# Row sums from a column of ones, and the low part of E on GpSimd

**Trace summary.** One profiled execution on the slowest core, in us unless ns is written; L12 is line 12 of the kernel. 1 busy time (PEld: TensorE's weight loads), 2 busy tenths in 40 slices (PEclk: granted clock), 3 DMA queues, 4 the chain that ended last, 5 costly groups with the idle time before them and its releaser, 6 DMA issues. The chain is left out here.

```text
span 1002.7 us, 18364 instructions
## 1 busy us (share of the span) xinstructions
PE 950.5 (95%) x4490; PEld 782.4 (78%) x4490; DVE 864.0 (86%) x1702; ACT 691.0 (69%) x1266; POOL 499.8 (50%) x547
## 2 busy tenths in 40 slices
PE   4889999999999989999999999999999999999993
PEld 3668888888888768888788788788878878878873
DVE  5488888888888978799799889979979989997986
ACT  6767666666663658776767777777777777777751
POOL 1233233223322657565656656656656665656661
PEclk9999999999999999999999999999999999999997
DMA  9999989888873344543344333333323334232421
GB/s 334 320 346 301 362 259 282 267 278 268 271 220 121 105 147 185 200 137 119 141 166 148 110 117 123 112 137 109 138 99 132 114 111 140 102 141 107 146 67 49
DMA packets 54042, 176.37 MB, mean 176 GB/s; under 512 B 6354, under 2 KB 20466, under 8 KB 45170
## 3 DMA queue, kind: packets, MB, share of 16 engines
q1 hardware_dynamic: 54002, 175.94, 52.2%
HBM read 159.12 MB, written 16.79 MB: 175 GB/s over the span
## 5 line engine op out<-in xcount | busy, mean ns | idle before, releaser
L519 POOL TENSOR_TENSOR acc<-acc,em 128x512 f32<-128x512 f32 x184 | 271.6, 1476 | 182.6 <-DVE w L956 82.4
L1103 PE MATMUL bank<-X,af 128*128 128x512 f32 x1024 | 261.0, 404 | 5.6 <-DVE X L744 4.8
L902 DVE TENSOR_TENSOR elo<-em,ehi 128x512 fp32r<-128x512 f32 x256 | 260.7, 1019 | 0.0
L893 DVE SCALAR_TENSOR_TENSOR em<-bank,qsr,af 128x512 f32<-128x512 f32 x256 | 190.6, 744 | 56.5 <-ACT bank L655 53.6
L1103 PEld LDWEIGHTS bank<-X,af 128*128 128x128 f32 x1024 | 187.9, 191 | 43.4 <-issue 5.6
L655 ACT ACTIVATE bank<-slB,nsr 128x512 f32 (+1 forms) x256 | 175.1, 684 | 53.8 <-DVE em L893 51.6
L651 ACT ACTIVATE af<-adjw 128x512 fp32r (+1 forms) x256 | 161.0, 629 | 65.6 <-PE bank L1194 61.5
L1193 PE MATMUL bank<-af,xs 128*128 128x512 f32 x512 | 202.2, 395 | 2.6 <-DVE otA_lo L911 2.6
L1204 PE MATMUL bank<-ehi,xs 128*128 128x512 f32 x512 | 201.7, 394 | 3.0 <-ACT ehi L664 2.6
L1205 PE MATMUL bank<-ehi,xs 128*128 128x512 f32 x512 | 200.7, 392 | 0.0
L1194 PE MATMUL bank<-af,xs 128*128 128x512 f32 x512 | 200.2, 391 | 0.0
(11 more groups left out here) (97 smaller groups left out, 1044.4 us busy)
## 6 DMA issues: line engine op xcount, KB each, us to landing
raw<-in_adj_dram SPq DMA_DIRECT2D x128, 512.0 KB, 5.1
xs<-x_parts SPq DMA_DIRECT2D x64, 1024.0 KB, 4.8
x_parts<-x1p SPq DMA_DIRECT2D x32, 256.0 KB, 5.7
xe<-x_parts SPq DMA_DIRECT2D x32, 256.0 KB, 3.6
X_in<-in_x_dram SPq DMA_DIRECT2D x8, 512.0 KB, 8.7
xres<-in_x_dram SPq DMA_DIRECT2D x32, 128.0 KB, 4.0
adj_spill<-adjw SPq DMA_DIRECT2D x2, 2048.0 KB, 8.5
adjw<-adj_spill SPq DMA_DIRECT2D x2, 2048.0 KB, 9.7
```

What stands on the lines that cost most here:

```text
L519: pool.tensor_tensor(acc[:, :], acc[:, :], em[:, k % EM_SLOTS, :], ALU.add).then_inc(s_rs, 1)
L893: dve.scalar_tensor_tensor(out=em[:, k % EM_SLOTS, :], in0=e1x[:, :], scalar=qsr[:, col:col + 1], in1=af[:, k % AF_SLOTS, :].bitcast(F32), ...
L902: dve.tensor_tensor(elo[:, (k - 1) % EH_SLOTS, :], em[:, (k - 1) % EM_SLOTS, :], ehi[:, (k - 1) % EH_SLOTS, :].bitcast(F32), ALU.subtract) ...
L1103: ins = pe.matmul(bank[i][:, :], af0[:, unit, j * P:(j + 1) * P], X[:, unit * JU + j, :], start=(unit == 0 and j == 0), stop=(unit == UNIT ...
```

**Old kernel.**

| what | value |
|---|---|
| time, median of 3 runs | 1004.01 us (1003.26 to 1006.96) |
| profiled execution, its time and span | 1004.53 us, 1002.7 us |
| busy: TensorE, VectorE, ScalarE, GpSimd | 950.5, 864.0, 691.0, 499.8 us |
| row sums on TensorE (L1217), first and last start | 399.4 and 976.9 us |
| GpSimd's addition (L519) waits for VectorE's `mv` (L979), 400 to 1000 us | 66.3 us, 28 times, longest 2.4 us |
| GpSimd's two operations for the norm scale (L484, L486), timeline at 971 us | 0.64 and 0.55 us |
| ScalarE waits for the transposes (L561 for L1092), 20 to 345 us | 68.8 us, 52 times |

**Task.**

```
x  = layernorm(x + relu((D^-1 (A + I) x + x) W0 + b0))         # layer 0
h  = x Wsa ;  score[i,j] = h[i].a_left + h[j].a_right
E  = where(A != 0, exp(-leaky_relu(score, 0.01)), 0)            # layer 1
x_a = (E h) / (rowsum(E) + 1e-5) ;  x_b = A (x Wg) + bg
x  = layernorm(x + sigmoid(ga * x_a + gb * x_b))                # ga, gb: gates from (A x, x)
```

**Change tried.** The parts of x get one more column each: ones in the high part, zeros in the low part. The second half of the columns then starts at column 129, so that the accumulators hold columns 0 to 127, 129 to 255 and the sum, and column 128 is dropped. A row of x sums to zero after the layer norm, so the dropped column is minus the sum of the others, and row 128 of each weight matrix is subtracted from the other rows. The row sum comes out of the weight product as one more column, and `acc`, the matmuls `row_sums` and VectorE's `sums` go. GpSimd makes `elo`. The exponential has two PSUM banks in place of one; the weight product has one bank for each of its halves in place of two. In layer 0 TensorE turns both halves of a tile before it sums the tile before.

```diff
-    x1_dram = nc.dram_tensor("x1_parts", [N, 2 * D], F32, kind="Internal").ap()
+    x1_dram = nc.dram_tensor("x1_parts", [N, 2 * DR], F32, kind="Internal").ap()
...
-        e1x = bank[6]
-        qE, qA = [bank[4][:, 0:D], bank[4][:, D:2 * D]], [bank[5], bank[7]]
-        qE_last = [bank[4][:, 0:D], bank[6][:, 0:D]]
-        den_ps = bank[7]
+        e1x = bank[6:8]
+        qE, qA = [bank[4]] * TPB, [bank[5]] * TPB
+        qE_last, qA_last = [bank[4], bank[6], bank[2], bank[0]], [bank[5], bank[7], bank[3], bank[1]]
...
+            kept = ((0, P, 0, 0), (0, P - 1, 1, DROPPED + 1), (P - 1, P, 1, DROPPED))
+            for p0, p1, c, d in kept:
+                sp.dma_start(Wsa_sb[p0:p1, c, 0:D], Wsa[d:d + p1 - p0, :]).then_inc(s_w3, 16)
...
+            for a, W in enumerate((Wsa, Wg)):
+                sp.dma_start(Wrow[:, a, 0:D], on_all(W[DROPPED:DROPPED + 1, :])).then_inc(s_w3, 16)
...
-            def sum_step(n, k):
...
-                    pool.tensor_tensor(acc[:, :], acc[:, :], em[:, k % EM_SLOTS, :], ALU.add).then_inc(s_rs, 1)
-            pool.wait_ge(s_mm, UNITS * NT)
+            def low(n, k):
+                pool.wait_ge(s_ehi, n + 1)
+                after(pool, s_step, n - EH_SLOTS + 1)
+                pool.tensor_tensor(elo[:, k % EH_SLOTS, :], em[:, k % EM_SLOTS, :],
+                                   ehi[:, k % EH_SLOTS, :].bitcast(F32), ALU.subtract).then_inc(s_elo, 1)
             for k in range(NT):
-                sum_step(k, k)
+                low(k, k)
                 if k in (6, 13):
                     tile(NT + (k + 1) // 7, (k + 1) // 7)
+                if k == 23:
+                    pool.wait_ge(s_w3, 16 * 17)
+                    pool.memset(Wsa_sb[:, 0, D:DG], 0.0).then_inc(s_wd, 1)
+                    pool.memset(Wsa_sb[:, 1, DR:DG], 0.0).then_inc(s_wd, 1)
+                    pool.tensor_copy(Wsa_sb[:, 1, D:DR], ident[:, P - 1:P]).then_inc(s_wd, 1)
+                if 24 <= k < 28:
+                    whole, row, n = ((Wsa_sb, 0, D), (Wg_sb, 1, DG))[(k - 24) // KC]
+                    pool.tensor_tensor(whole[:, k % KC, 0:n], whole[:, k % KC, 0:n], Wrow[:, row, 0:n], ALU.subtract)\
+                        .then_inc(s_wd, 1)
...
-                    if k == FIRST_SUMS:
-                        pool.wait_ge(s_denp, p + 1)
-                    for t in range(TPB):
-                        if k == EPI[t] + GATED:
-                            pool.wait_ge(s_w1, p * TPB + t + 1)
-                        if k == EPI[t] + RESIDUAL:
-                            pool.wait_ge(s_mv, p * TPB + t + 1)
-                        if k == EPI[t] + NORMED:
-                            pool.wait_ge(s_res, p * TPB + t + 1)
-                    sum_step(p * NT + NT + k, k)
+                    low(p * NT + NT + k, k)
...
-                if not isinstance(n, int) or n > 0:
-                    low(n, k)
-
-            def low(n, k):
-                dve.wait_ge(s_ehi, n)
-                after(dve, s_step, n - EH_SLOTS)
-                dve.tensor_tensor(elo[:, (k - 1) % EH_SLOTS, :], em[:, (k - 1) % EM_SLOTS, :],
-                                  ehi[:, (k - 1) % EH_SLOTS, :].bitcast(F32), ALU.subtract).then_inc(s_elo, 1)
...
             def tile(m, i):
-                for h in range(2):
-                    if there(m):
+                if there(m):
+                    for h in range(2):
                         turn(m, i, h)
-                    for unit in (2 * h, 2 * h + 1):
-                        if there(m - 1):
-                            sum_unit(m - 1, (i - 1) % 2, unit)
-                        if unit == 0 and there(m - 2):
-                            turn_pooled(m - 2, i)
+                for unit in range(UNITS):
+                    if there(m - 1):
+                        sum_unit(m - 1, (i - 1) % 2, unit)
+                    if unit == 0 and there(m - 2):
+                        turn_pooled(m - 2, i)
...
-                hi = [tile[:, c * P:(c + 1) * P] for c in range(KC)]
-                lo = [tile[:, D + c * P:D + (c + 1) * P] for c in range(KC)]
+                hi = [tile[:, c * (P + 1):c * (P + 1) + P] for c in range(KC)]
+                lo = [tile[:, DR + c * (P + 1):DR + c * (P + 1) + P] for c in range(KC)]
...
-            def row_sums(count):
-                pe.wait_ge(s_rs, (count + 1) * NT)
-                after(pe, s_qr, count * TPB)
-                for t in range(TPB):
-                    ins = pe.matmul(den_ps[:, DEN + t:DEN + t + 1], acc[:, t * P:(t + 1) * P], consts[:, 3:4],
-                                    start=True, stop=True, skip_group_check=True)
-                ins.then_inc(s_denp, 1)
```

More of the change, by code:

```diff
@@ L30 @@
 AHEAD = 4
-FIRST_SUMS = 8
+DROPPED = P
 TILE0 = 10
@@ L48, in two_layer_graph_kernel @@
     JU = NT // UNITS
-    x1_dram = nc.dram_tensor("x1_parts", [N, 2 * D], F32, kind="Internal").ap()
+    DR = D + 1
+    x1_dram = nc.dram_tensor("x1_parts", [N, 2 * DR], F32, kind="Internal").ap()
     sl_dram = nc.dram_tensor("s_left", [NT, P], F32, kind="Internal").ap()
@@ L94, in two_layer_graph_kernel @@
         gr = keep("gr", [P, 2, 2], F32)
-        den_sb = keep("den_sb", [P, TPB], F32)
+        den_sb = keep("den_sb", [P, 2], F32)
         b0B = keep("b0B", [P, D], F32)
@@ L111, in two_layer_graph_kernel @@
         u = keep("u", [P, D], F32)
-        x1p = keep("x1p", [P, 2, 2 * D], F32R)
+        x1p = keep("x1p", [P, 2, 2 * DR], F32R)
         unit_size = JU * 2 * D * mybir.dt.size(F32)
-        xs, _, at = sb("xs", [P, XS_SLOTS, PACK, 2 * D], F32R, at=a_raw)
-        assert at <= a_rowb
-        slB0, _, at = sb("slB0", [P, CHUNK], F32, at=a_rowb)
+        xs, _, at = sb("xs", [P, XS_SLOTS, PACK, 2 * DR], F32R, at=a_raw)
+        assert at - XS_SLOTS * P <= a_rowb
+        slB0, _, at = sb("slB0", [P, CHUNK], F32, at=max(at, a_rowb))
         slT1, _, at = sb("slT1", [NT, P], F32, at=at)
@@ L148, in two_layer_graph_kernel @@
                                           for name in ("otA_hi", "otA_lo", "otE_hi", "otE_lo"))
-        Wsa_sb, Wsa_hi, Wsa_lo = parts("Wsa_sb", D)
+        Wrow, _, _ = sb("Wrow", [P, 2, DG], F32, at=a_af0)
+        Wsa_sb, Wsa_hi, Wsa_lo = parts("Wsa_sb", DG)
         Wg_sb, Wg_hi, Wg_lo = parts("Wg_sb", DG)
@@ L222, in two_layer_graph_kernel @@
         s_ol = sem("s_ol")
-        s_denp = sem("s_denp")
+        s_wd = sem("s_wd")
         s_den = sem("s_den")
@@ L406, in _ @@
                 sp.wait_ge(s_x1out[i], 16 * NT // 2)
-            sp.dma_start(Wsa_sb[:, :, :], Wsa.rearrange("(c p) n -> p c n", p=P)).then_inc(s_w3, 16)
-            sp.dma_start(Wg_sb[:, :, 0:D], Wg.rearrange("(c p) n -> p c n", p=P)).then_inc(s_w3, 16)
+            kept = ((0, P, 0, 0), (0, P - 1, 1, DROPPED + 1), (P - 1, P, 1, DROPPED))
+            for p0, p1, c, d in kept:
+                sp.dma_start(Wsa_sb[p0:p1, c, 0:D], Wsa[d:d + p1 - p0, :]).then_inc(s_w3, 16)
+                sp.dma_start(Wg_sb[p0:p1, c, 0:D], Wg[d:d + p1 - p0, :]).then_inc(s_w3, 16)
+                for a, v in enumerate((Wa, Wb)):
+                    sp.dma_start(Wg_sb[p0:p1, c, D + a:D + a + 1],
+                                 v[0:1, d:d + p1 - p0].rearrange("o (p b) -> (o p) b", b=1),
+                                 allow_slow_non_contiguous=True).then_inc(s_w3, 16)
+            for a, W in enumerate((Wsa, Wg)):
+                sp.dma_start(Wrow[:, a, 0:D], on_all(W[DROPPED:DROPPED + 1, :])).then_inc(s_w3, 16)
             for a, v in enumerate((Wa, Wb)):
-                sp.dma_start(Wg_sb[:, :, D + a:D + a + 1], v[0:1, 0:D].rearrange("o (c p) -> p c o", p=P),
-                             allow_slow_non_contiguous=True).then_inc(s_w3, 16)
+                sp.dma_start(Wrow[:, 1, D + a:D + a + 1], on_all(v[:, DROPPED:DROPPED + 1])).then_inc(s_w3, 16)
             sp.dma_start(bgB[:, :], on_all(bg.rearrange("(o n) -> o n", o=1))).then_inc(s_w3, 16)
@@ L459, in _ @@
                 pool.memset(consts[:, c:c + 1], v).then_inc(s_const, 1)
-            pool.wait_ge(s_const, 6)
+            pool.memset(x1p[:, :, D:DR].bitcast(F32), 1.0).then_inc(s_const, 1)
+            pool.memset(x1p[:, :, 2 * DR - 1:2 * DR].bitcast(F32), 0.0).then_inc(s_const, 1)
+            pool.wait_ge(s_const, 8)
             pool.affine_select(out=ident[:, :], in_=ident[:, :], compare_op=ALU.not_equal, fill=1.0,
@@ L643, in tables, with step @@
                     .then_inc(s_tabe, 1)
-            def step(n, sl, slot, k):
+            def step(n, sl, slot, k, first=False):
                 T, b = group_of(k // PACK), k % PACK
@@ L651, in step @@
                 act.activation(af[:, k % AF_SLOTS, :], chunk, ACT.Copy, bias=-ZERO).then_inc(s_af, 1)
-                after(act, s_em, n)
+                after(act, s_em, n if first else n - 1)
                 if not isinstance(n, int):
                     past(act)
-                act.activation(e1x[:, :], sl, ACT.Exp, bias=nsr[:, T * PACK + b:T * PACK + b + 1],
-                               scale=SLOPE - 1.0).then_inc(s_e1, 1)
```

(88 more changed lines are left out.)

12 lines of the change are left out of this document (2 added, 10 removed).

**Predicted.** TensorE was taken to bound both layers; removing the row sums (8.3 us busy plus 7.9 us idle, 16.2 us) gave an estimated gain of 16 us from 1004 us, so 988 us, range 982 to 997.

**Outcome.** The edit saved 0.66% of the run time.

| | before | after |
|---|---|---|
| time, median | 1004.71 us (4 runs, 1003.26 to 1006.96) | 998.17 us (4 runs, 997.87 to 998.96) |
| profiled execution, its time and span | 1004.53 us, 1002.7 us | 998.3 us, 996.5 us |
| ratio, 95% interval | | 0.9934 (0.9914 to 0.9955) |

The kernel became 6.5 us faster; 16 us were forecast, and 998.17 us lies just above the range.

What follows compares the result with a forecast made beforehand.

Steps and rivals of the forecast that it cites:

- The ones column rides in matmuls that exist already: In the steps' matmuls and the weight product: the ones column needs no new matmuls, and two more columns cost almost nothing.
- The 17 weight loads: In the first block: with GpSimd's seven preparing operations, these loads may stall it once, 1 to 3 us.
- The row sums: In the second layer's eight blocks: 8.3 us of TensorE matmuls plus 7.9 us waiting for GpSimd, 16.2 us gained.
- work that leaves VectorE is worth nothing by itself: In both layers: TensorE bounds, so only what TensorE no longer does or waits for counts.
- GpSimd making the low part fits: Per block: 32 low parts at 1.63 us plus 14.4 us of norm scales, 66.6 us in all, fit into 82.5 us.
- the feared slow GpSimd: In a block: low parts beyond 2.13 us set its time; at 2.2 us the kernel takes 1022 us; slower 0.06.
- Turning both halves first is near neutral: In the first layer: turning both halves before summing should be near neutral, since ScalarE waits for TensorE there.

**Why the prediction was wrong.**

Times below are for the whole kernel unless a block is named; a block is one of the eight groups of 512 rows of layer 1.

**The main cause.** The change had a gain of 30 us in it, nearly twice the 16 us forecast, and gave 23.4 us of it back through two side effects that the prediction had as nothing or as small: slower matmuls (14.4 us) and one stop (9.0 us). With both taken out (weight loads split, x back on the 512-byte grid) the kernel took 977.33 us, 0.9701 of the time before; as changed it took 998.17 us, 0.9934. That the time came to lie only just above the range is luck: the two losses, and a gain missed on the other side, partly cancelled.

**"The ones column rides in matmuls that exist already": this step failed, as a term put at nothing.** The number of matmuls stayed, but each became slower. The column moved the slices of x that TensorE loads off the 512-byte grid on which they and the moving tensors (the chunks of A and E that stream past them) had lain. The pitch, the distance between the starts of two matmuls of a step, grew from 0.2280 to 0.2329 us, over 2,560 matmuls. In the kernel before, the buffer of x moved by 64 bytes alone gave 0.2336 us; moved together with the moving tensors it gave 0.2279 us. With the weight loads split, putting x back on the grid took the ratio from 0.9844 to 0.9701: 14.4 us. The traces give the same by another way: the pitch fell from 0.2329 to 0.2272 us, and 2,560 x 0.0057 us are 14.6 us. This was the larger loss.

**The 17 weight loads "may stall it once, 1 to 3 us": the place was right, the size was not.** Loads of 127 rows held the issuing queue for up to 5.66 us each, the load of x behind them came 7.6 us late, and the matmuls after the stop ran at a granted clock of 0.66. Splitting the 127 rows into 112 and 15 took the ratio from 0.9934 to 0.9844: 9.0 us.

**The row sums, "16.2 us over eight blocks, all on the path": this step failed, and so did "work that leaves VectorE is worth nothing by itself".** The kernel before, with the row-sum matmuls and their wait taken out alone, took 1009.08 us beside 1007.20 us: nothing was gained, since TensorE then waited up to 2.9 us for VectorE at the start of the next block, and ran at a lower granted clock behind that wait (0.59 over 4 us). With GpSimd's additions, and the wait for them, taken out alone it took 990.55 us beside 1007.50 us, and a block fell from about 82.4 to 80.17 us: VectorE's low part, which had run beside those additions, went from 1.02 us on average to 0.68 us. With the row-sum matmuls gone as well a block took 79.13 us; the last 1.04 us are what these matmuls keep TensorE busy in a block (8.3 / 8 us), so they do count once VectorE is in time, and nothing is left for the second PSUM bank of the exponential, which no run changed alone. TensorE's 97% busy share in the window read (68.22 of 70 us) was true and misleading: once a block it stood waiting for an engine whose own busy share held time lost to GpSimd. The gain per block was 3.3 us in place of 2.0 us, and two thirds of it came with the additions.

**GpSimd making the low part fits: right.** It took 1.33 us where at most 1.63 us was allowed for, and TensorE waited 0.4 us for it in the whole run; the feared slow GpSimd did not come. But the move bought nothing of its own: with the low part on VectorE, and none of this work on GpSimd, blocks took the same 79.13 us. Removing the additions was the point, not who does the low part.

**Turning both halves first is near neutral: a little too low.** With the old order of layer 0's transposes put back into the kernel of 977.33 us, layer 1 began 5 us later and the ratio was 0.9732 in place of 0.9701; averaged over all profiles layer 1 began 3.7 us earlier with the new order, and a gain of about 3 us is likely, not certain.

**The sum.** From the ratios, with 1004.71 us: -30.0 us (additions, row sums, layer 0's order), +14.4 us (pitch), +9.0 us (stop) make -6.6 us; measured were -6.5 us. The three are differences of one chain of ratios, so that they add up tests nothing. What tests the first is the traces: eight blocks at 3.3 us and about 3 us of layer 0 make 29 us.

**What to carry to other kernels.**

A busy TensorE is not the same as a block bound by TensorE: take away a suspected wait alone, and look which wait takes its place. GpSimd work can be paid for by VectorE instructions beside it: compare an instruction's time with and without that work (here 1.02 and 0.68 us for the low part, but 0.74 and 0.75 us for `em`) before its removal is put at nothing. Before an operand grows by one column, check where its slices come to lie with respect to the operand it is multiplied with, and what becomes of the row counts of loads; here the one column cost 14.4 us by the place of its slices, and loads of 127 rows cost 9.0 us.

**What was not expected of the hardware.**

- The pitch of layer 1's matmuls depends on the place of the loaded slices relative to the moving tensors: 0.2272 to 0.2280 us at a distance of a whole number of 512 bytes, 0.2313 to 0.2336 us at the other places tried, with weight loads of 188 to 189 ns on average in all of them. The Trainium skill, TensorE: Matmul & The Clock Gate, section "Step-by-step: what each phase is for", says that loading the next weights takes nothing from the running matmul, since both have ports of their own. By that alone the place should not matter, and it did, by 2%; whether the weight load is what takes the time no run here shows. The dependence does not cover everything either: in layer 0 the two operands lie at the same place of the grid, and 16 matmuls in a row still come every (3.90 - 0.39) / 15 = 0.234 us:

```profile
253.70 3.90 PE L1103 MATMUL bank<-X,af 128*128 128x512 f32 x16
```

- With the low part on VectorE in the changed kernel, VectorE stopped for 4.6 to 4.9 us at its loop's jump back, five times, and not at all there after 64 instructions were put ahead of the loop; one stop of 5.2 us at the loop's entry came in their place. The Trainium skill, Runtime: NRT & Kernel Launch, section "Instruction fetch mechanics", says that a jump to code that is not held any more waits for it to be fetched; the runs agree as far as the place of the code decided, and show nothing of what is held.
- VectorE's tiny instructions suffer too beside GpSimd's low parts: in the kernel after, an operation on 128x2 elements (`gc`) takes 1108 ns on average, 159 ns before. VectorE, busy 46.72 of 70 us, has room for it there.
